# Eight pieces of the expert weights' low parts, subtracted two a turn behind the places of the last pairs

### What is the reference?

```python
h = tok(x, mask, ...)                      # embedding sum and layer norm, 16 sequences of 128 tokens, 256 wide
h = h + attn(layernorm(h), Wq, Wkv, Wproj) # 16 query heads, 4 key heads, normalised and rotated
h = h + ffn(layernorm(h), ...)             # mixture of 8 experts, the 2 best of each token

scores = xf @ W_gate + b_gate
topk_val, topk_idx = jax.lax.top_k(scores, 2)
w = einsum('nk,nke->ne', topk_val, one_hot(topk_idx, 8))
hid = relu(einsum('nd,edh->neh', xf, W1) + b1)
y = einsum('neh,ehd->ned', hid, W2) + b2
out = einsum('ned,ne->nd', y, w)
```

### What does the change do?

Before, DVE subtracts one piece of W1 a turn in turns 7 to 10, between the normalised attention outputs and the next work, and the four pieces of W2 behind the table. After, it subtracts two pieces a turn in the same four turns, W1 and then W2, behind the places of that turn, and none behind the table. The number and size of the pieces stay.

```diff
                 if live(i - 2):
                     normalise_outputs(i - 2)
-                if 0 <= i - 7 < PIECES:
-                    low_weights(w1_f, i - 7, i - 6)
                 if live(i + 1):
                     embedding_scaled(i + 1)
                     attention_statistics(i + 1)
@@
                     squared_norms(i)
                 if live(i - 4):
                     places(i - 4)
+                if i >= PAIRS - 1 and i - PAIRS + 1 < PIECES:
+                    for n in range(2 * (i - PAIRS + 1), 2 * (i - PAIRS + 2)):
+                        low_weights((w1_f, w2_f)[n // PIECES], n % PIECES, n + 1)
                 if live(i):
                     rotate_keys(i)
                     norms(i)
@@
             V.tensor_scalar(ring_wait[:], ring_count[:], 16.0, None, ALU.mult).then_inc(ring_steps, 1)
 
-            for c in range(PIECES):
-                low_weights(w2_f, c, PIECES + c + 1)
-
             V.tensor_tensor(swapped[:, :, 0], topi[:, :, 1], topi[:, :, 0], ALU.is_gt).then_inc(swap_steps, 1)
```

### What does the profiler show before the change?

One profiled execution on the slowest core, in us unless ns is written; L12 is line 12 of the kernel. 1 busy time (PEld: TensorE's weight loads), 2 busy tenths in 40 slices (PEclk: granted clock), 3 DMA queues, 4 the chain that ended last, 5 costly groups with the idle time before them and its releaser, 6 DMA issues.

```text
span 268.4 us, 6012 instructions
## 1 busy us (share of the span) xinstructions
PE 235.2 (88%) x1474; PEld 159.4 (59%) x1482; DVE 212.0 (79%) x719; ACT 129.0 (48%) x263; POOL 125.6 (47%) x125
## 2 busy tenths in 40 slices
PE   7979979999999999999799899699999999999000
PEld 3433526464656465755456444499999999998000
DVE  2597768988999999959736779588788888888594
ACT  1022686888787968877663300234343333442000
POOL 4355565565668761606062573025445454545200
PEclk9999999999999999999999999999999999999855
DMA  6547555636943320201020237244445545541998
GB/s 202 189 155 197 167 105 141 163 75 182 313 77 98 46 75 4 79 0 60 22 79 7 74 115 201 79 118 110 131 126 151 130 111 124 156 130 45 281 364 302
DMA packets 28505, 34.79 MB, mean 130 GB/s; under 512 B 3828, under 2 KB 25977, under 8 KB 28220
## 3 DMA queue, kind: packets, MB, share of 16 engines
q1 hardware_dynamic: 17900, 18.83, 24.7%
q0 software_dynamic: 6576, 11.84, 16.6%
q10 hardware_dynamic: 4000, 3.77, 4.2%
HBM read 21.92 MB, written 13.42 MB: 132 GB/s over the span
## 4 chain that ended last, share of the span: by engine, by line
PE 37%; issue 26%; POOL 18%; DMA 8%; DVE 5%; ACT 3%; SPq 1%; DVEq 0%; POOLq 0%
POOL x_rows L441 10%; PE ps L488 6%; PE ps L489 6%; PE ps L490 6%; POOL h L387 5%; PE ps L664 4%; DMA qst<-x_rows 3%; POOL rstd L414 3%; PE ps L752 3%; DVE h L1362 3%; DMA prob<-y_rows 2%; PE ps L773 2%; PE ps L542 2%; PE ps L559 2%; DMA x_rows<-rows,dest 2%
## 5 line engine op out<-in xcount | busy, mean ns | idle before, releaser
L470 POOL DMA_INDIRECT y_rows<-yd,to_row x39 | 38.4, 984 | 48.2 <-DVE yd L1355 46.9
L441 POOL DMA_INDIRECT x_rows<-rows,dest x32 | 31.5, 983 | 32.2 <-DVE dest L1211 24.4
L830 ACT ACTIVATE prob<-ps,rn 128x512 f32<-128x512 f32 x64 | 38.7, 687 | 8.9 <-remote 8.2
L817 ACT ACTIVATE xT_hi<-ps 128x256 fp32r<-128x256 f32 x39 | 15.0, 385 | 40.9 <-PE ps L752 40.9
L681 PE MATMUL ps<-blank 128*128 128x512 f32 x64 | 32.5, 644 | 1.4 <-DVE blank L993 1.4
L488 PE MATMUL ps<-w_hi,xT_hi 128*128 x78 | 25.4, 326 | 0.6 <-ACT xT_hi L817 0.6
L488 PE MATMUL ps<-w_hi,yT_hi 128*128 x78 | 25.1, 322 | 0.1
L965 ACT ACTIVATE yT_hi<-ps 128x256 fp32r<-128x256 f32 x39 | 15.0, 386 | 21.1 <-PE ps L773 20.6
L1314 DVE TENSOR_TENSOR xT_lo<-ps,xT_hi 128x256 fp32r<-128x256 f32 x39 | 16.6, 425 | 10.7 <-ACT xT_hi L817 10.0
L414 POOL TENSOR_TENSOR rstd<-var_e,half 128x2 f32<-128x2 f32 x16 | 12.2, 764 | 27.3 <-DVE var_e L1022 27.2
L387 POOL DMA_INDIRECT h<-w_word,widx x16 | 21.9, 1369 | 6.6 <-issue 3.7
(11 more groups left out here) (139 smaller groups left out, 559.9 us busy)
## 6 DMA issues: line engine op xcount, KB each, us to landing
qst<-x_rows SPq DMA_DIRECT2D x39, 129.0 KB, 2.4
w_lo<-w SPq DMA_DIRECT2D x4, 1024.0 KB, 5.7
biases<-b SPq DMA_DIRECT2D x2, 1024.0 KB, 7.2
prob<-y_rows SPq DMA_DIRECT2D x4, 512.0 KB, 5.7
later<-y_rows SPq DMA_DIRECT2D x8, 256.0 KB, 7.1
out<-h ACTq DMA_DIRECT2D x8, 256.0 KB, 3.1
h<-w_pos SPq DMA_DIRECT2D x2, 512.0 KB, 3.6
x_rows<-pad_rows SPq DMA_DIRECT2D x1, 903.0 KB, 13.7
```

Source lines behind the costliest of these rows:

```text
L441: nc.gpsimd.indirect_dma_start(out=x_rows, out_offset=bass.IndirectOffsetOnAxis(ap=dest[:, t, k:k + 1], axis=0), in_=rows[:, t % (2 * RBUF ...
L470: nc.gpsimd.indirect_dma_start(out=y_rows, out_offset=bass.IndirectOffsetOnAxis(ap=to_row[:, t:t + 1], axis=0), in_=slot_y[:, n, :], in_of ...
L830: nc.scalar.activation(prob[:, a, g, :], bank(S_BANK + g), ACT.Exp, scale=rn[:, p % 2, c:c + 1]).then_inc(probs_ready[a], 1)
```

### How long did it take before?

| | before |
|---|---|
| median of 3 runs | 274.8 us (270.39, 274.8, 275.47) |
| profiled execution, its time | 270.21 us |
| profiled execution, its span | 268.4 us |
| TensorE (PE) busy | 235.2 us, 88% |
| DVE busy | 212.0 us, 79% |
| ScalarE (ACT) busy | 129.0 us, 48% |
| POOL busy | 125.6 us, 47% |
| share of the chain that ended last: PE, "issue", POOL | 37%, 26%, 18% |

### What did the forecast say?

The prediction took the first slot's load, waiting for POOL's last scatter, to bound the end: scores 1.3 us later, 0.6 us given back, 0.3 us from pair 7's routing, about 1.0 us; 274.8 + 1.0 = 275.8 us, range 271.2 to 277.3.

### What happened to the run time?

Change in run time: +1.1%.

The changed kernel takes 275.12 us, the median of 20 runs (273.07 to 277.73); the kernel before takes 273.34 us over 20 runs (269.81 to 275.54). The ratio is 1.0108, with a 95% interval of 1.0071 to 1.0144, so the change costs some 2 to 4 us. The ratio leaves out runs over 1.5% above the fastest of their kernel, nine of the 20 before and one of the 20 after, which is why it lies above that of the two medians, 1.0065. The profiled execution takes 273.63 us with a span of 271.8 us, against 270.21 and 268.4 us.

What follows compares the result with a forecast made beforehand.

Steps and rivals of the forecast that it cites:

- the four pieces behind the table were free: Behind the table, DVE's four pieces take 4.63 us while PE idles until 170.10, waiting for the first slot's load, not DVE.
- the scores of the last pair start 1.3 us later, and 0.6 us come back since a piece no longer stands ahead of the places of pair 6: Turn 7's two pieces move the scores from 128.87 to near 130.2; in turn 10 about 0.6 us is given back.
- the scatters end 1.0 us later, 0.3 us of it from the routing of pair 7: POOL's scatters end about 1.0 us later: scores 1.3 later, 0.6 given back, pair 7's routing held up 0.3.
- its last term: In turn 10, the two pieces behind pair 6's places hold up the routing of pair 7 by 0.3 us.
- the end moves only as far as the scatters do: The first slot's load waits for the last of eight scatters, so the kernel's end moves with them, about 1.0 us.
- The forecast time, 275.8 us: Whole kernel: 274.8 + 1.0 = 275.8 us, range 271.2 to 277.3, chance 0.88 of staying within 2%.
- base of 274.8 us: Whole kernel: the starting time to which the prediction added its 1.0 us; the three runs before spread by 5 us.
- the step of 1.0 us: Whole kernel: the predicted slowdown, taken from the scatters ending about 1.0 us later.

### Why was the prediction right in direction and too small in its step?

**The main cause** is that two pieces, 2.36 us of DVE's in-order work, came to stand between the squares of the last pair, for which DVE waits on ScalarE, and the keys and queries of that pair, behind an idle time of 2.17 us that they could have filled. The scores of that pair started 1.50 us later and the last scatter of token rows 1.44 us later. With these two pieces alone put back ahead of the squares, the last scatter came 40.96 us after the first one of pair 3, against 42.46 us in the changed kernel and 41.06 us before: all of the delay was gone. (That scatter is a mark whose start the change doesn't move.) The delay costs about 1.0 us by itself; 1.3 us more are seen to go with TensorE's clock, which falls behind the longer wait for the first slot.

**Forecast: the four pieces behind the table were free.** Right. DVE idles 7.26 us there after the change, and the first slot's products still wait for the slot's load, 2.27 us.

**Forecast: the scores of the last pair start 1.3 us later, and 0.6 us come back since a piece no longer stands ahead of the places of pair 6.** Right: 1.50 us later, and the first scatter of pair 6 0.75 us later. With the pieces of turn 7 put back this scatter came 0.79 us sooner than in the kernel before, told from the first scatter of pair 3; that is what the moved piece gives back.

**Forecast: the scatters end 1.0 us later, 0.3 us of it from the routing of pair 7.** Too small, and its last term is wrong. It took each scatter at its old length. A scatter that POOL starts while DVE subtracts is held up: the first one of pair 6 took 1.69 us and not 0.96, and with no pieces in turn 10 it took 0.95. The two pieces of turn 10 held the routing of pair 7 up by 0.06 us and not 0.3: without them its places came 37.61 us after the first scatter of pair 3, against 37.67 us. So, told from the first scatter of pair 3, the last one is 1.40 us late: 1.50 us of late scores, less 0.79 us, and 0.69 us of block. Without the block 0.46 us come back, since POOL then waits for the places of pair 7, which the late scores hold up too.

The Trainium skill's GPSIMD Engine Reference, § Specifications, says that POOL shares its SBUF interfaces with VectorE and contends with instructions that have two SBUF inputs, as these subtractions have. The Trainium skill's DMA: Bandwidth & Descriptors, § SWDGE vs HWDGE vs iDMA, adds that POOL writes the descriptors of its DMAs to SBUF. The rows agree where a scatter starts under a subtraction, with 1.7 against 0.96 us. Where a subtraction starts under a scatter they show no block, 0.96 us beside the four pieces before, so by which step the scatter is held up stays open.

**Forecast: the end moves only as far as the scatters do.** This step failed. The first slot came 2.17 us later, not 1.44, so PE was idle for 2.27 us ahead of it where it had been idle for 1.66. Its granted clock then fell to 1.2 GHz for the first slots (0.61 in the stretch from 173 to 176 us), and 1.33 us more were lost by POOL's first send of a finished slot. With 14 blank products instead of 12 ahead of the first slot, which leave PE idle for 0.18 us, those 1.33 us were gone and the changed kernel's runs at full clock took 270.62 to 271.07 us, against 273.07 us for its fastest run without them. In the kernel before, two blank products fewer were enough to bring the lower clock with no piece moved. The Trainium skill's page TensorE: Matmul & The Clock Gate, Part 1, says that an idle PE falls back to 1.2 GHz. The rows agree on the level; here it fell behind 2.27 us of idle time.

So of the 2.9 us that the ratio gives, about 1.0 us is the late scatters at full clock. The rest goes with the longer idle time and the lower clock; 1.3 us of that is seen directly in the profiled execution, and the 0.6 us left over are not shown by a row. Why the first slot arrived 0.73 us later than the last scatter's shift explains stays open. The chain puts it on the landing of that scatter, 5.30 us against 4.52, and not on the slot's load. From the start of the last scatter to the first slot it took 6.94 to 7.11 us in the three traces with the pieces in their old places and 6.94 to 7.67 us in the five others, so single executions don't settle it.

**The forecast time, 275.8 us, lay close to the 275.12 us measured** partly by luck. Its base of 274.8 us, a median of three runs, was 1.5 us above the median of twenty, and the step of 1.0 us was too small by 0.8 us by the medians, and by 1.9 us by the ratio.

### What carries over to other kernels?

Work that is to be hidden belongs ahead of a wait that its in-order engine has anyway, and not between that wait and what the critical chain needs next: the same two pieces left the last scatter where it was on one side of the squares and made it 1.4 us late on the other. Before you move work out of a place, see whether anyone waits for its end there. A short idle time of TensorE ahead of a dense stage is a price of its own, since a small delay can cost the stage its clock.

### What did the runs show of the hardware that was not expected?

- A VectorE subtraction of two SBUF tiles holds up an indirect DMA that POOL starts to issue under it. In all eight traces the 17 scatters that started 0.36 to 0.38 us into two such pieces took 1.69 to 1.76 us in place of 0.95 to 1.03. The seven that were under way for 0.24 to 0.40 us when a subtraction began took 0.95 to 0.97 us. In the changed kernel the long ones ended 0.2 to 0.3 us ahead of the end of the two pieces, in all four turns.
- The granted clock at the first slots stayed at its upper level behind 1.66 and 1.74 us of idle time, and fell behind 1.81, 2.27 and 3.39 us. These are single executions; each had one or two short waits of PE right behind.
- The spread of 6 to 8 us between runs of one kernel goes with the mean granted clock in most of them: the kernel before takes 269.15 to 270.56 us at 0.969 and more, and 274.1 to 277.65 us at 0.930 to 0.941. With the pieces of turn 7 put back, one run at 0.971 still took 272.86 us.
